# Four cross-attention layers on eight cores: a different order for the transfers of rows and later weights

**Profiler page.** The page is one execution under the profiler, slowest core; times in us unless marked ns, Lnnn a source line. Parts: engine busy times, 40 slices in busy tenths (PEclk is TensorE's granted clock), DMA queues, the critical chain, the costliest instruction groups (busy, mean ns, idle before and its releaser), DMA issues.

```text
span 225.7 us, 4287 instructions; the slowest of 8 cores (220.9 to 225.7 us)
## 1 busy us (share of the span) xinstructions
PE 213.1 (94%) x1493; PEld 189.6 (84%) x1493; DVE 151.6 (67%) x468; ACT 129.7 (57%) x331; POOL 83.0 (37%) x118
## 2 busy tenths in 40 slices
PE   4799999987999999999999998899999999999994
PEld 3549999876998999999888897879988888888892
DVE  0453478746757652865978786478898637988881
ACT  2263598734659332667647575557876624746650
POOL 2032749612075640166946652312857110000000
PEclk9999999997999999999999999999999999999999
DMA  5999979993020376002530322000000000000000
GB/s 78 285 289 319 285 187 283 308 342 107 3 94 0 97 286 270 4 0 93 170 111 1 96 93 93 0 4 0 0 3 0 1 3 0 1 3 0 3 0 20
DMA packets 8260, 22.20 MB, mean 98 GB/s; under 512 B 848, under 2 KB 3776, under 8 KB 7856
## 3 DMA queue, kind: packets, MB, share of 16 engines
q1 hardware_dynamic: 8016, 21.89, 31.4%
q10 hardware_dynamic: 224, 0.04, 0.1%
HBM read 21.82 MB, written 0.11 MB: 97 GB/s over the span
## 4 chain that ended last, share of the span: by engine, by line
PE 78%; DMA 12%; DVE 3%; issue 2%; SPq 2%; POOL 1%; ACT 1%
PE bank L378 43%; PE bank L512 10%; DMA wk_raw<-in_wk 6%; PE bank L497 6%; DMA x_wq<-in_wq 5%; PE bank L562 5%; PE bank L436 4%; PE bank L540 4%; PE bank L529 3%; PE bank L490 2%; POOL wk_lo L895 1%; SPq L347 1%; DVE probs L768 1%; PE bank L400 1%; ACT v L587 1%
## 5 line engine op out<-in xcount | busy, mean ns | idle before, releaser
L895 POOL TENSOR_TENSOR wv_lo<-wv_raw,wv_hi 128x256 fp32r<-128x256 f32 (+1 forms) x46 | 33.8, 764 | 26.6 <-ACT wv_hi L587 26.6
L895 POOL TENSOR_TENSOR wk_lo<-wk_raw,wk_hi 128x256 fp32r<-128x256 f32 (+1 forms) x45 | 33.0, 763 | 27.2 <-ACT wk_hi L587 27.2
L378 PE MATMUL bank<-wv_hi,ctxT_hi 128*125 128x256 f32 (+1 forms) x140 | 42.5, 304 | 0.1
L378 PE MATMUL bank<-wv_hi,ctxT_lo 128*125 128x256 f32 (+1 forms) x140 | 40.2, 287 | 0.0
L378 PE MATMUL bank<-wv_lo,ctxT_hi 128*125 128x256 f32 (+1 forms) x140 | 40.1, 287 | 0.0
L630 ACT ACTIVATE probs<-probs,neg_max 112x375 f32<-112x375 f32 x64 | 38.3, 607 | 0.3 <-DVE neg_max L768 0.3
L587 ACT ACTIVATE pT<-bank 125x336 fp32r<-125x336 f32 x64 | 25.4, 449 | 19.2 <-PE bank L512 18.9
L378 PE MATMUL bank<-ctxT_hi,wk_hi 128*128 128x376 f32 x92 | 32.5, 353 | 0.0
L725 DVE TENSOR_TENSOR v<-bank,v 125x256 fp32r<-125x256 f32 (+1 forms) x39 | 15.7, 408 | 23.2 <-ACT v L587 22.8
L378 PE MATMUL bank<-ctxT_lo,wk_hi 128*128 128x376 f32 x92 | 30.8, 335 | 0.0
L378 PE MATMUL bank<-ctxT_hi,wk_lo 128*128 128x376 f32 x92 | 30.7, 334 | 0.0
(11 more groups left out here) (94 smaller groups left out, 380.6 us busy)
## 6 DMA issues: line engine op xcount, KB each, us to landing
wv_raw<-in_wv SPq DMA_DIRECT2D x11, 512.0 KB, 4.6
wk_raw<-in_wk SPq DMA_DIRECT2D x11, 512.0 KB, 6.3
wo<-in_wo SPq DMA_DIRECT2D x3, 1024.0 KB, 15.4
x_wq<-in_wq SPq DMA_DIRECT2D x2, 1024.0 KB, 9.5
first<-in_ctxT_wk SPq DMA_DIRECT2D x4, 316.0 KB, 8.1
x_wq<-in_wq SPq DMA_DIRECT2D x1, 768.0 KB, 12.2
wv_raw<-in_wv_wide SPq DMA_DIRECT2D x1, 640.0 KB, 8.5
rows_in<-in_rows SPq DMA_DIRECT2D x1, 560.0 KB, 18.1
```

The costliest lines, as they stand in the source:

```text
L378: last = nc.tensor.matmul(dst, lhs(a, c), rhs(b, c), start=(i == 0), stop=(i == total - 1))
L895: return nc.gpsimd.tensor_tensor(dst, raw, hi.bitcast(F32), ALU.subtract)
```

**Timings so far.**

| what | before |
|---|---|
| time, median of 3 runs (range) | 225.65 us (224.69 to 226.02) |
| the profiled execution's own time | 227.49 us |
| span of its slowest core (core 5) | 225.7 us |
| spans of cores 0 to 7 | 223.1, 225.3, 224.0, 220.9, 223.0, 225.7, 223.2, 221.9 us |
| granted TensorE clock, cores 1 and 5; core 4; the others | 0.992; 0.998; 1.000 |
| busy on core 5: TensorE, VectorE, ScalarE, GpSimd | 213.1, 151.6, 129.7, 83.0 us |
| moved by DMA on core 5 | 22.20 MB |

**Reference program.**

```python
def big_layer(x, ctx):                  # layers 0, 1 and 3: 16 heads of 64
    q, k, v = x @ Wq, ctx @ Wk, ctx @ Wv
    logits = einsum('bhqd,bhkd->bhqk', q, k) * HEAD_DIM ** (-0.5) + col_bias
    out = einsum('bhqk,bhkd->bhqd', softmax(logits), v)
    return out @ Wo + bo + x

def small_layer(x, ctx):                # layer 2: 16 heads of 16, 4 heads of keys and values
    q, k, v = rmsnorm(x) @ wq, ctx @ wk, ctx @ wv
    return x + attention(q, k, v) @ wo
```

**Modification.** The load of `rows` (560 KB) goes from ahead of the weights of unit 2 to a place between units 4 and 5. The query and output weights of layer 1 (1,024 KB each) and of the small layer (512 KB each) go from ahead of unit 4 to behind unit 5. GpSimd waits for `rows` and makes the first base (`x` plus bias) at the attention of pair 5 and no longer at the first values step of unit 3.

```diff
             unit_weights(1)
             sp.dma_start(wo[:, 0], io["wo"][0]).then_inc(sems["dma_wo0"], 16)
-            sp.dma_start(rows_in[:], io["rows"]).then_inc(sems["dma_rows"], 16)
             unit_weights(2)
             unit_weights(3)
             sp.dma_start(wk2_raw[:], io["wk2"]).then_inc(sems["dma_wk2"], 16)
+            unit_weights(4)
+            sp.dma_start(rows_in[:], io["rows"]).then_inc(sems["dma_rows"], 16)
+            unit_weights(5)
+            layer_weights(1)
             sp.dma_start(wq2[:], io["wq2"]).then_inc(sems["dma_wq2"], 16)
             sp.dma_start(wo2[:], io["wo2"]).then_inc(sems["dma_wo2"], 16)
-            layer_weights(1)
-            for u in range(4, 2 * QUARTERS):
-                unit_weights(u)
+            unit_weights(6)
+            unit_weights(7)
             layer_weights(2)
...
-                if step == ("values", 3, 0):
+                if step == ("attend", PAIRS - 3):
 
                     pool.wait_ge(sems["dma_rows"], 16)
                     base(0, x_in)
+                if step == ("values", 3, 0):
                     pool.wait_ge(sems["act_wk2"], 1)
                     low(wk2[LO][:], wk2_raw[:], wk2[HI][:]).then_inc(sems["pool_wk2"], 1)
```

**Forecast.** TensorE, busy 94% of the span, was taken as the bound. Core 5's 225.7 us less 2.2 (stand) and 1.7 (low clock) gave 221.8; with cores 0 and 2 at 221.7 and 222.2, the forecast was 222.0 us, range 220.6 to 223.9.

**Outcome.** Run time went down by 0.83%.

The kernel took 223.82 us (median of 11 runs, 223.13 to 224.93) against 225.67 us before (median of 11 runs, 224.53 to 227.03): a ratio of 0.9917, 95% interval 0.989 to 0.9944, so it is faster by 1.85 us.

The account below looks back on a forecast made before the run.

Parts of the forecast that it names:

- What bounds the kernel: Whole kernel: TensorE, busy 94% of the span; the change gives back only its idle or slow time near the moved transfers.
- Which part of the change counts: Taking the 3 MB from ahead of unit 4's keys brings the gain; GpSimd's late wait for the rows costs nothing.
- What bytes ahead cost: Ahead of unit 4's keys: 3 MB at roughly 300 GB/s is some 10 us; keys land near 38, before ScalarE's 44.9.
- The moved weights in by 57 us: Layer 1's and the small layer's weights go out at about 44 us, in by 57 us, well before 85 us.
- The way to a slower kernel that was named: Moved 3 MB delays unit 6's keys past their split at about 69 us; longer stall, low clock, 227 us; slower: 0.03.
- The sum: Core 5: 225.7 - 2.2 - 1.7 is 221.8 us; cores 0 and 2 at 221.7 and 222.2; slowest sets about 222 us.
- The term of 1.7 us for the low clock: Core 5 after TensorE's 2.23 us stand: granted clock of 0.64 for 4.80 us costs about 1.7 us more.

**Why the prediction was right, and where its size was off.**

The main cause of the 1.85 us is that ScalarE no longer stands for the keys weights of unit 4, the first unit of layer 1, which now come in ahead of 3 MB of later weights. Before the change it stood 1.7 to 3.7 us for them on every core, and TensorE 0.3 to 2.3 us behind it. Two runs show this from either side: with the 3 MB of later weights alone moved behind unit 5 the ratio was 0.9931 (0.9892 to 0.997), and with no transfer moved but the split of those keys put one head pair later on ScalarE it was 0.9898 (0.9811 to 0.9986), where the whole change has 0.9917. The measured 223.82 us lies inside the range of 220.6 to 223.9 us by only 0.08 us: the mechanism held, and the gain was half of the one forecast.

- **What bounds the kernel.** That TensorE's standing near 50 us is what the change can give back held: the stand is gone on all cores, and on core 5 TensorE is busy for all of the 3.20 us from 49 us on in which it had been busy 0.97.
- **Which part of the change counts.** That the 3 MB carry the gain held, and that the rows and GpSimd's later base cost and bring nothing held within the noise: with the rows moved alone the ratio was 1.0006 (0.996 to 1.0051).
- **What bytes ahead cost.** The step was that bytes come in at some 300 GB/s, so that 3 MB ahead of a load are about 10 us and the keys without them land near 38 us. It held: on core 5 they were issued at 32.93 us and were in by 37 us (0 GB/s from 37 to 38 us), some 11 us earlier than before. With the rows' 560 KB added behind the 3 MB, TensorE's stand grew by 1.97 us on the mean of the cores, which is 291 GB/s; this compares one execution of each kernel. The Trainium skill, in "DMA: Bandwidth & Descriptors", section "Queues, rings and completion order", says that descriptors of one queue are consumed in ring order on each DMA engine; this growth agrees with it.
- **The moved weights in by 57 us.** The forecast was too early: 297 GB/s still came in between 52.2 and 57 us on core 5, and the last of them, issued at 46.44 us, took 13.6 us, so they were in at about 60 us. It cost nothing. No load of keys weights took over 15.4 us on that core, so unit 6's, issued at 47.84 us behind the moved weights, were in by 63.2 us, and ScalarE reached their split at 74.39 us without a wait. The way to a slower kernel that was named, the same stall at unit 6, therefore did not come. (The prediction read that split at about 69 us; the split at 69.39 us before is unit 5's, and unit 6's came at 79.35 us.)
- **The sum: the step that failed.** The sum took the terms from core 5's span, 225.7 us in the profiled execution, and called the remainder, 222 us, the kernel's time. As a span it is what came out: over the 11 executions after the change the slowest core's span is 222.0 us at the median (221.3 to 223.1, so that the tenth agrees is luck). But the time lies above the slowest core's span by 1.8 us in every one of them (1.76 to 1.84), and before as well (227.49 less 225.7); 222.0 and 1.8 make 223.8, and 223.82 us was measured.
- **The term of 1.7 us for the low clock.** The prediction read it on core 5, where the granted clock was 0.64 for 4.80 us behind the stand. It belongs to the profiled execution and, more often than not, not to the usual one. That execution took 227.49 us, 1.8 us over the median of 225.67, and two of its cores had a mean clock of 0.992. Of 14 more executions of the kernel before, taken with the other runs and within 1.5% of the fastest, nine had no core below 0.998; their median time is 225.49 us and their slowest spans ran from 222.9 to 224.8 us. The other five, with one or two cores at 0.985 or 0.992, have a median of 226.67 us. So the median kernel before had the stand to lose and mostly not the low clock: 3.7 us were forecast from 225.65, and 1.85 were there. This and the step on the sum are one miss seen from both ends: 227.49 less 3.7 is 223.8 us.

**What to carry to other kernels.**

An engine that works in order turns one late load into a wait for all that stands behind it, so look at where the load's first reader stands in its engine's order: bytes needed at 85 us had gone ahead of bytes needed at 45 us, and either end mends it, the later bytes or the reader. Before subtracting terms from a span, set the profiled execution beside the median of the times: what it has over the median may be a term that the median never had, and the time is not the span. When a change moves a wait's cause, count the bytes ahead of the load; adding a dose of them (here 560 KB, for 1.97 us more of standing) tells a cause from a coincidence, as removing them does.

**What the runs showed of the hardware.**

Whether the clock falls was not settled by the length of TensorE's stand near 50 us alone. With the rows moved alone, core 0 stood 1.7 us of the 3.00 us below (busy 1.30) and then had a granted clock of 0.66 for 5.00 us:

```profile
48.00:51.00 3.00, 1.30 (x11) 1.09 (x10) 2.51 (x10) 2.64 (x9) 2.77 (x4) 1.00 1.02 266
51.00:56.00 5.00, 5.00 (x29) 4.01 (x28) 2.48 (x7) 1.02 (x3) 0.02 (x1) 0.66 0.45 162
```

With the rows between the 3 MB and unit 4, core 0 stood 2.8 us (busy 2.19 of 5.00) and kept the full clock:

```profile
49.00:54.00 5.00, 2.19 (x19) 1.98 (x19) 2.83 (x10) 3.92 (x10) 2.78 (x4) 1.00 0.66 253
54.00:60.00 6.00, 6.00 (x45) 5.40 (x44) 4.57 (x14) 3.22 (x10) 0.00 (x0) 1.00 0.27 87
```

The Trainium skill, in "TensorE: Matmul & The Clock Gate", section "What's actually happening", tells of two levels, 1.2 and 2.4 GHz, set by how busy the engine has been recently; a mean of 0.66 fits a mixture of the two, and the falls here came behind a stand. Why the longer stand on that core brought none stays open: no run shows it. What a fall costs can be estimated from the row: what took 5.00 us at 0.66 of the clock would take 3.3 us at the full clock, so 1.7 us are lost.
